# The subtraction of remainders moves from GpSimd to VectorE in the stage between two attentions

**Profiler page.** One profiled execution on the slowest core, in us unless ns is written; L12 is line 12 of the kernel. 1 busy time (PEld: TensorE's weight loads), 2 busy tenths in 40 slices (PEclk: granted clock), 3 DMA queues, 4 the chain that ended last, 5 costly groups with the idle time before them and its releaser, 6 DMA issues. The chain is left out here.

```text
span 1041.6 us, 26418 instructions; the slowest of 8 cores (1037.3 to 1041.6 us)
## 1 busy us (share of the span) xinstructions
PE 958.8 (92%) x11115; PEld 447.7 (43%) x11115; DVE 757.4 (73%) x1337; ACT 837.7 (80%) x912; POOL 110.5 (11%) x138
## 2 busy tenths in 40 slices
PE   5789999999999999999999987986999999999998
PEld 3345445455454444454555442653333333333343
DVE  2559989989899889899899563846455555547835
ACT  4688888888888878888888554657999999999672
POOL 2000000000000000000000003687002103031200
PEclk9589999999999999999999999987999999999999
DMA  6001011111101010111011100367542222221101
GB/s 184 1 22 42 22 26 38 28 37 33 30 22 42 21 42 22 35 29 42 22 42 22 42 22 1 89 215 246 151 109 80 73 70 73 75 68 51 27 1 41
DMA packets 57921, 58.34 MB, mean 56 GB/s; under 512 B 17326, under 2 KB 52468, under 8 KB 57804
## 3 DMA queue, kind: packets, MB, share of 16 engines
q1 hardware_dynamic: 53168, 44.74, 17.0%
q0 software_dynamic: 4624, 11.92, 3.3%
q10 hardware_dynamic: 12, 0.00, 0.0%
HBM read 22.55 MB, written 17.29 MB: 38 GB/s over the span
## 5 line engine op out<-in xcount | busy, mean ns | idle before, releaser
L1450 DVE TENSOR_TENSOR arena<-arena 128x1024 f32<-128x1024 f32 x256 | 301.2, 1222 | 25.6 <-ACT arena L829 25.5
L902 ACT ACTIVATE arena<-ps 128x1024 f32<-128x1024 f32 x256 | 252.3, 1030 | 34.9 <-PE ps L1118 32.4
L938 ACT ACTIVATE arena<-ps 128x1536 f32<-128x1536 f32 x192 | 258.7, 1657 | 2.5 <-PE ps L1283 2.5
L1501 DVE TENSOR_TENSOR arena<-ps,arena 128x1024 bf16<-128x1024 f32 x128 | 156.7, 1224 | 56.9 <-PE ps L1088 44.9
L1598 DVE TENSOR_TENSOR arena<-arena,mask 128x128 f32<-128x128 f32 x512 | 115.8, 289 | 112.1 <-ACT arena L938 112.0
L1303 PE MATMUL ps<-arena 128*9 128x512 f32 (+7 forms) x2048 | 161.2, 411 | 0.6 <-DVE arena L1598 0.6
L875 ACT ACTIVATE arena<-ps 128x1024 bf16<-128x1024 f32 x128 | 131.5, 1029 | 35.0 <-PE ps L1088 32.9
L1153 PE MATMUL ps<-arena 128*32 128x256 f32 x2048 | 137.8, 383 | 7.9 <-DVE arena L1450 5.2
L1118 PE MATMUL ps<-arena 32*128 32x256 f32 x2048 | 142.6, 380 | 0.0
L1283 PE MATMUL ps<-Yall,arena 51*128 51x512 bf16 (+7 forms) x1024 | 119.5, 293 | 13.5 <-ACT arena L938 9.6
L1134 PE MATMUL ps<-arena,same 128*32 128x256 f32 x2048 | 131.5, 386 | 0.0
(11 more groups left out here) (193 smaller groups left out, 798.6 us busy)
## 6 DMA issues: line engine op xcount, KB each, us to landing
arena<-arena SPq DMA_DIRECT2D x128, 128.0 KB, 2.7
arena<-kst SPq DMA_DIRECT2D x128, 96.0 KB, 2.3
kst<-arena POOLq DMA_DIRECT2D x7, 768.0 KB, 4.6
X<-in_x SPq DMA_DIRECT2D x8, 512.0 KB, 9.9
kst<-arena POOLq DMA_DIRECT2D x7, 512.0 KB, 5.8
attn<-arena SPq DMA_DIRECT2D x120, 18.0 KB
kst<-arena POOLq DMA_DIRECT2D x7, 256.0 KB, 5.9
qst<-arena SPq DMA_DIRECT2D x12, 128.0 KB, 2.5
```

Source lines behind the costliest of these rows:

```text
L902: act.activation(slots[:, 2 * duo:2 * duo + 2], pair("scores", 2 * t + duo).rearrange("p (n s q) -> p n s q", n=2, s=2), ACT.Exp, scale=SC ...
L938: act.activation(ring[:, u % 4, c * BPC * HALF:(c + 1) * BPC * HALF], bank(BPC * ((f + 1) % 2), BPC), ACT.Exp).then_inc(d_exp, 1)
L1450: dve.tensor_tensor(e, e, spread_r[g % 2].rearrange("p n q -> p (n q)"), ALU.mult).then_inc(b_norm, 1)
L1501: dve.tensor_tensor(v, pair("second", u), v, ALU.max).then_inc(b_both, 1)
```

**Old kernel.**

| | before |
|---|---|
| median of 3 runs | 1043.96 us (1042.44 to 1083.6) |
| the profiled execution's own time | 1043.66 us |
| its span on the slowest core | 1041.6 us (cores: 1037.3 to 1041.6) |
| PE busy | 958.8 us (92%) |
| ACT busy | 837.7 us (80%) |
| DVE busy | 757.4 us (73%) |
| POOL busy | 110.5 us (11%) |
| ACT L938 (exponentials of the second attention) x192 | 258.7 us busy |

**Computes.**

```python
def _L0_conv_ref(input, ...):                 # first attention: 4 heads of 32, over 1024 positions, 8 images
    x = (input - mean) * scale + shift
    qkv = jnp.einsum('oc,bchw->bohw', pw_w, x)
    ...
    out = jnp.einsum('oc,bchw->bohw', out_w, out) + out_b[None, :, None, None]
    return out + input

def _L1_attn_ref(x, w_qkv, w_proj, qn_w, kn_w):   # second attention: 64 heads of 2, causal, 8 images x 1024
    qkv = x @ w_qkv.T
    q, k, v = jnp.split(qkv, 3, axis=-1)
    q = _rmsnorm(heads(q), qn_w)
    k = _rmsnorm(heads(k), kn_w)
    v = heads(v)
    att = jnp.einsum('bhtd,bhsd->bhts', q, k) * scale
    att = jnp.where(causal, att, jnp.float32(-1e+30))
    att = jax.nn.softmax(att, axis=-1)
    y = jnp.einsum('bhts,bhsd->bhtd', att, v)
    y = y.transpose(0, 2, 1, 3).reshape(B, T, C)
    return y @ w_proj.T

x = _L0_conv_ref(x, ...)
t = _to_tokens(x)
t = t + _L1_attn_ref(_ln_t(t), ...)           # _ln_t: layer norm over the 128 channels
t = t + _L1_ffn_ref(_ln_t(t), ...)            # 8 experts, gated
```

**Modification.** VectorE subtracts the remainders "rs", behind the values of the turn and ahead of its parts of the bound on the scores. GpSimd keeps "lo" and the stores. The waits for "rs" name VectorE's semaphore instead of GpSimd's. The operands, buffers and the number of instructions stay the same.

```diff
@@ c_orders
         if in_parts(last):
             act += [("hi", last)]
-            pool += [("rs", last)]
+            dve += [("rs", last)]
@@ gpsimd, in the loop over turns, behind "lo" and the stores of old
-                if in_parts(last):
-                    to, n = (planes_q, nq) if last == OWN_Q else (planes[PLANE[last]], nk[last % 2])
-                    CA.after(pool, ("hi", last))
-                    for x in [x for x in ITEMS[:max(0, i - 2)] if x != OWN_K][-1:]:
-                        CG.after(pool, ("lo", x))
-                    CG.done(pool.tensor_tensor(rest[(i - 1) % 2], n, to[:, 0:2, :], ALU.subtract), ("rs", last))
@@ scalar
                 if in_parts(old):
                     to, n = parts_of(old)
-                    CG.after(act, ("rs", old))
+                    CD.after(act, ("rs", old))
                     CA.done(act.activation(to[:, 2:4, :], rest[i % 2], ACT.Copy), ("md", old))
@@ vector, ahead of the normalization of last
                     if 2 <= last < B:
-                        CG.after(dve, ("rs", last - 2))
+                        CD.after(dve, ("rs", last - 2))
                         CA.after(dve, ("hi", last - 2))
@@ vector, behind the values of it
+                if in_parts(last):
+                    to, n = (planes_q, nq) if last == OWN_Q else (planes[PLANE[last]], nk[last % 2])
+                    CA.after(dve, ("hi", last))
+                    for x in [x for x in ITEMS[:max(0, i - 2)] if x != OWN_K][-1:]:
+                        CG.after(dve, ("lo", x))
+                    CD.done(dve.tensor_tensor(rest[(i - 1) % 2], n, to[:, 0:2, :], ALU.subtract), ("rs", last))
                 if last == OWN_K:
```

**Forecast.** It took the chain of waits through the plane buffers between the attentions (about 650 to 722 us) as the bound; minus 1.8, plus 4.2, minus 2.2 made 0.2 us more, so 1044.0 us, range 1040.5 to 1047.5.

**Effect.** The edit hardly moved the run time (+0.35%).

| | before | changed |
|---|---|---|
| median of 20 runs | 1044.13 us | 1046.84 us |
| ratio, with its 95% interval | | 1.0035 (1.0019 to 1.0052) |
| spans of the profiled execution by core | 1037.3 to 1041.6 us | 1038.7 to 1053.8 us |

The change makes the kernel slower by 0.35% (3.7 us by the ratio, 2.7 by the medians), where no change was forecast. The spread of the changed kernel's cores in the table is of that kind: its cores 2 and 3 lost their 12 us in the first attention, which the change doesn't touch. So the traces are compared on core 5, the core of the rows of before.

A forecast was written before the change was run, and what follows sets the result against it.

The forecast's parts named there:

- The gain in the middle: Between the attentions, plane-buffer chain from image 1 on: GpSimd's "lo" starts sooner without the remainder; "hi" of image 5 gains 1.8 us.
- strongest way to be slower: VectorE's collisions with GpSimd eat the middle's gain while 4.2 us at the end stay: 1048.2 us; slower by over 2%, chance 0.02.
- The late normalization: Last turn: image 7's normalization stands behind image 6's subtraction, held by "lo", and starts 4.2 us later; second score chunk waits.
- What comes back: Amid the exponentials: "md" of image 6 no longer waits 1.35 us, plus some ScalarE slack; about 2 us return, 2.2 in the sum.
- the sum: Whole change, between the attentions: minus 1.8, plus 4.2, minus 2.2, or 0.2 us more, counted as nothing.
- one term: Last turn on VectorE: the cast at 715.38 took 2.16 us until "lo" ended, so the subtraction ends 3.4 us behind "hi"'s start.

**Why the prediction was wrong.**

**The main cause.** The kernel became slower because the subtraction of image 6 now stands ahead of the normalization of image 7 on VectorE, at the start of the second attention. That makes the normalization late, by 4.1 us against the rounding of image 6. In the same kernels image 7's last cast on VectorE meets GpSimd's clearings of two query buffers, which hold it for 4.92 us instead of 0.69. With that one subtraction moved and the other seven left on GpSimd, the kernel took 1048.18 us against 1044.06 for the kernel before and 1045.91 for the whole change (here and in the next sentence, medians of the runs in which every core kept a mean granted clock of 0.96 or more). With the whole change, but this subtraction behind the normalization, it took 1043.43 us, and 1041.93 with the clearings out of the way as well, where the kernel before took 1044.51 on that chip. By its ratio to the kernel before (1.0032, interval 1.0005 to 1.0058) the kernel with that one subtraction moved is clearly slower; the ratios of the two kernels with it behind the normalization (1.0005 and 1.0017) have intervals that take in 1, so that they are faster than the kernel before rests on these medians and on the steps of the traces.

**The range held, the forecast of no change didn't.** The median was 1046.84 us, within 1040.5 to 1047.5; the forecast was 1044.0, no difference, and the ratio is 1.0035 (1.0019 to 1.0052), clear of it.

**The gain in the middle: right.** The prediction took 1.8 us off the chain through the plane buffers, since image 1's lowest planes on GpSimd would no longer wait for a subtraction of 2.15 us. The five traces that have all eight subtractions on VectorE reach the rounding of image 5 ("hi" on ScalarE) at 65.4 us behind the last centring of the tokens on ScalarE, in the mean of 38 cores; the kernel before and the one with only the last subtraction moved reach it at 67.4 us (16 cores). So 2.0 us. The prediction's strongest way to be slower, that this gain would be eaten by collisions of VectorE with GpSimd, did not happen, though on core 5 three of the subtractions in the middle were held there too (2.1 to 2.4 us instead of 1.23).

**The late normalization: right in mechanism, its price a little too large.** The prediction expected the subtraction of image 6 to be held by GpSimd's own subtraction ("lo") and the normalization of image 7 to come 4.2 us later, and put all 4.2 into its sum. The subtraction did take 2.31 us instead of 1.23, and against the rounding of image 6 the normalization came 4.1 us later. But the second exponential came only 3.6 us later (13.0 us behind the rounding of image 5, where it was 9.5).

**What comes back: mis-sized.** The prediction counted 2.2 us of it as returned by ScalarE's shorter wait for the middle planes of image 6. Up to the eighth exponential 1.4 us came back (10.4 us for that stretch, where it was 11.8). (Its text says "about 2" and its sum 2.2; and the sum, 0.2 us more, gives 1044.2 from 1043.96, not the 1044.0 that it names. Neither changes the outcome.)

**The step that failed: the sum ended there.** Up to the eighth exponential the terms add up to about nothing, as forecast: minus 2.5, plus 3.6, minus 1.4, or 0.3 us less than before. But the next stretch, up to the twenty-first, took 20.2 us instead of 17.8, and the prediction had no term for it. Two things are in these 2.4 us. The first is a held cast: VectorE's cast of image 7's middle planes, which took 0.69 us, took 4.92. The ninth exponential waits for the planes that come from it, and the products of TensorE with the values wait for masks that stand behind it on VectorE. With GpSimd's clearings put later the cast took 0.77 us and that stretch 18.1. The second is the clock: where TensorE had stood idle for 6.97 us ahead of the second chunk of scores, instead of 2.86, and then for masks, its clock stayed at 1.2 GHz for 27 us in three of eight cores, where it had been 14 to 17 in every core before; those three took 21.9 us for the stretch, the other five 19.2. With the normalization early again and the cast still held (4.15 us) no core passed 17.1 us at that clock, and all eight took 19.1. So the cast alone costs about a microsecond there (19.1, against 18.2 with the clearings later as well). Cores whose clock was undisturbed in this stretch passed 19.2 us only in traces that had both the late normalization and the held cast: three of eight in the changed kernel (21.9), three of eight in its repeat (20.7 twice and 22.0) and one of eight with the last subtraction alone moved (20.6). The time is that of the slowest of eight cores, so a few are enough.

The prediction had the sign of this in front of it. It used a cast that took 2.16 us, held by GpSimd, to size one term, and did not look where the next cast of the same shape stood against GpSimd's work once both had moved. In the kernel before that cast started 1.34 us ahead of GpSimd's clearings and passed; in the changed kernel it started 0.80 us ahead and did not.

**Why the subtraction and the cast were held.** The Trainium skill, page "SBUF — State Buffer", section "Who interferes with whom", says that a cast in a two-port mode and a GpSimd instruction exclude each other for a whole instruction, and that a VectorE instruction with two inputs in SBUF meets only those of GpSimd's that read SBUF. The traces agree: in the kernel before, masks with two inputs in SBUF went on at 0.28 us each beside a clearing, which only writes, while in the changed one clearings held the cast; and GpSimd's "lo", which reads, held the subtraction for 1.1 us. Where the page has the block last for one instruction, the cast here was held through two clearings, 3.56 us, though its record starts 0.80 us ahead of the first. The measurement decides.

**What stays open.** Not tried was a kernel in which TensorE's clock is the only difference, so the share of the 2.7 us between 19.2 and 21.9 that is the clock's alone is read from the traces and not isolated. Nor was the kernel tried that moves the other seven subtractions and leaves image 6's on GpSimd. With the subtraction of image 6 behind the normalization the cast was held all the same (4.15 us), and with that subtraction alone moved it was held too (4.91 us); so the hold does not need the late normalization, and how much of it the other seven bring is open. In the kernel before, the cast held back alone cost 3 to 4 us of run time (2.1 by the ratio, whose interval takes in no difference) but only 1 to 2 us of the stretch to the twenty-first exponential in the cores that could be read, and the rest of it was not found; taking the held cast out of the whole change gave back less, 1.2 us with the late normalization still there and 1.5 without it. The two kernels that came out under the one before did so by medians of four and six runs; their ratios are 1.0017 and 1.0005, with intervals that take in 1.

**What to carry to other kernels.**

When work moves to an engine that "has time", list what stands behind the new place on that engine's queue at every turn, the last one above all. In seven turns of eight this subtraction fitted or helped, and in the last it stood ahead of what the next stage starts with. And when one engine can hold up another's instructions, as GpSimd did VectorE's here, follow each instruction that can be held to its new time and see what the other is doing then: a shift of half a microsecond against the clearings (from 1.34 us ahead of them to 0.80) turned a cast of 0.69 us into one of 4.92.

**What the runs showed of the hardware that was not expected.**

- The start of the cast's record does not say who comes first. 1.34 us ahead of two clearings back to back it took 0.69 us; 0.80 us ahead of them, 4.92; 0.03 us ahead, 4.15. In the second case it would have ended 0.04 us ahead of the first clearing's record at the 0.77 us that it took in the same place among the stores with the clearings put later (an estimate from these two traces). In the last two it ended 0.55 us behind the second clearing, and the change from one clearing to the next did not let it in.
- Three stores issued by GpSimd, running at the same place, cost the cast almost nothing: 0.77 us instead of 0.69. The other way round, a store's issue took 0.82 us instead of 0.55 where the cast ran beside it in the kernel before.
